# The order of the waits ahead of each instruction, and a slot for each square, in a conditioned two-layer block

**Profiler page.** The page is one execution under the profiler, slowest core; times in us unless marked ns, Lnnn a source line. Parts: engine busy times, 40 slices in busy tenths (PEclk is TensorE's granted clock), DMA queues, the critical chain, the costliest instruction groups (busy, mean ns, idle before and its releaser), DMA issues.

```text
span 78.1 us, 1304 instructions
## 1 busy us (share of the span) xinstructions
PE 71.6 (92%) x281; PEld 36.9 (47%) x281; DVE 63.6 (81%) x188; ACT 56.6 (72%) x177; POOL 44.0 (56%) x54
## 2 busy tenths in 40 slices
PE   4999788898979999999999999999999999999950
PEld 1367546486453544435345444435453445654320
DVE  1095699999999999999998989993899999319560
ACT  4211603798999999999999999999999998700000
POOL 6000078996879999999997999999030120000000
PEclk9999999999999999999999999999999999999997
DMA  1699999999900000033030030070000035602844
GB/s 19 247 436 399 429 396 403 415 402 410 350 27 4 0 0 0 0 134 131 3 138 0 0 134 8 0 262 15 0 0 0 0 134 193 252 25 106 297 162 174
DMA packets 5047, 11.92 MB, mean 153 GB/s; under 512 B 688, under 2 KB 1200, under 8 KB 4912
## 3 DMA queue, kind: packets, MB, share of 16 engines
q1 hardware_dynamic: 4896, 11.33, 37.8%
q10 hardware_dynamic: 144, 0.52, 1.7%
HBM read 7.65 MB, written 4.19 MB: 152 GB/s over the span
## 4 chain that ended last, share of the span: by engine, by line
PE 77%; DVE 10%; issue 5%; ACT 4%; ACTq 0%; DVEq 0%
PE acc L1067 31%; PE acc L1043 29%; PE acc L966 6%; PE acc L1078 4%; DVE bn L644 4%; PE stat L1019 3%; ACT act L461 2%; PE acc L972 1%; DVE act L724 1%; PE acc L1087 1%; ACT h L417 1%; PE beta_ps L1094 1%; DVE stat_in L651 1%; DVE o_sb L777 1%; DVE acc L711 1%
## 5 line engine op out<-in xcount | busy, mean ns | idle before, releaser
L461 ACT ACTIVATE act<-act,cond 128x256 f32<-128x256 f32 x64 | 35.6, 598 | 1.4 <-DVE cond L637 0.5
L1043 PE MATMUL acc<-act,win_sb 128*128 128x512 f32 x56 | 26.2, 602 | 0.0
L1067 PE MATMUL acc<-act,wout_sb 128*128 128x512 f32 x56 | 25.7, 598 | 0.0
L332 POOL TENSOR_TENSOR rstd<-variance,minus_half 128x2 f32<-128x2 f32 (+1 forms) x14 | 10.4, 750 | 16.8 <-DVE variance L696 9.1
L347 POOL TENSOR_TENSOR act<-act,gamma_sb 128x512 f32<-128x512 f32 x13 | 16.4, 1283 | 0.6
L777 DVE SCALAR_TENSOR_TENSOR o_sb<-acc,const_sb,x_sb 128x512 f32<-128x512 f32 (+1 forms) x18 | 12.0, 684 | 4.5 <-PE acc L1067 4.1
L1067 PEld LDWEIGHTS acc<-act,wout_sb 128*128 128x128 f32 x56 | 10.3, 190 | 10.7 <-issue 7.2
L1043 PEld LDWEIGHTS acc<-act,win_sb 128*128 128x128 f32 x56 | 10.0, 190 | 10.8 <-issue 7.6
L485 ACT ACTIVATE squares<-acc,shift 128x256 bf16<-128x256 f32 x32 | 14.7, 467 | 0.1
L765 DVE SCALAR_TENSOR_TENSOR act<-acc,shift,gamma_sb 128x256 f32<-128x256 f32 x32 | 14.4, 475 | 0.0
L772 DVE SCALAR_TENSOR_TENSOR act<-act,rstd,beta_ps 128x512 f32<-128x512 f32 x16 | 11.8, 741 | 0.0
(11 more groups left out here) (67 smaller groups left out, 53.9 us busy)
## 6 DMA issues: line engine op xcount, KB each, us to landing
x_sb<-x_dram SPq DMA_DIRECT2D x7, 512.0 KB, 11.2
out_dram<-o_sb SPq DMA_DIRECT2D x14, 256.0 KB, 2.0
w_sb<-w_dram SPq DMA_DIRECT2D x1, 1024.0 KB, 6.2
wss_sb<-wss_dram SPq DMA_DIRECT2D x1, 768.0 KB, 8.5
x_sb<-x_dram ACTq DMA_DIRECT2D x1, 512.0 KB, 3.9
out_dram<-o_sb SPq DMA_DIRECT2D x4, 128.0 KB, 2.0
w_sb<-w_dram SPq DMA_DIRECT2D x1, 256.0 KB, 4.2
gamma_sb<-gamma_dram SPq DMA_DIRECT2D x1, 256.0 KB, 6.4
```

The lines of the kernel that those rows point to most:

```text
L332: nc.gpsimd.tensor_tensor(rstd[:, i, 0:k], variance[:, i, 0:k], minus_half[:, 0:k], ALU.pow).then_inc(rstd_ready, 1)
L461: return nc.scalar.activation(buf[:, c, b], buf[:, c, b], ACT.Silu, bias=cond[:, 1, c, i:i + 1], scale=cond[:, 0, c, i:i + 1], **kw)
L1043: mm = nc.tensor.matmul(y_slot(p, c)[:].rearrange("p b s -> p (b s)"), win_sb[:, k, c * P:(c + 1) * P], act1[:, p, k].rearrange("p b s -> ...
L1067: mm = nc.tensor.matmul(bank_of(("O", p, c, 0, BP))[:].rearrange("p b s -> p (b s)"), wout_sb[:, k, c * P:(c + 1) * P], act2[:, p, k].rear ...
```

**Starting point.**

| | before |
|---|---|
| median of 3 runs | 79.95 us |
| lowest to highest | 79.87 to 79.97 us |
| span of the profiled execution | 78.1 us |
| TensorE busy | 71.6 us (92%) |
| VectorE busy | 63.6 us (81%) |
| ScalarE busy | 56.6 us (72%) |
| GpSimd busy | 44.0 us (56%) |
| TensorE's share of the chain that ended last | 77% |

**Reference program.**

```python
def _layer_norm(x, gamma, beta, eps=1e-05):
    mean = jnp.mean(x, axis=(-2, -1), keepdims=True)
    var = jnp.mean(jnp.square(x - mean), axis=(-2, -1), keepdims=True)
    return (x - mean) * jax.lax.rsqrt(var + eps) * gamma + beta
...
h = _noise_encoding(t, E)
h = jax.nn.silu(h @ W1 + b1)
h = h @ W2 + b2
scale = (h @ Wsc + bsc)[:, None, :]
shift = (h @ Wsh + bsh)[:, None, :]
out = jax.nn.silu(scale * _layer_norm(x, gamma, beta) + shift)
out = out @ W_in + b_in
out = jax.nn.silu(scale * _layer_norm(out, gamma, beta) + shift)
out = out @ W_out + b_out
return out + x
```

**Change tried.** Three things are done. Where an instruction has several waits, they are reordered: the wait that is expected to be met last is written first, the others after it. Waits for things that are set once (weights, constants, padding) are taken out of the helpers and stand once in the engine's list of instructions, ahead of the first instruction that needs them. The squares, of which only the sums are used, get 32 slots instead of 4, so ScalarE no longer waits for its own earlier squares. Helpers that were never called, empty tables and the unused tile `x_junk` are removed as well. The order of the instructions on each engine is as before.

```diff
 
-N_SQUARES = 4
+N_SQUARES = 4 * NP
 TURN_1 = 6.25
 TURN_2 = 17.0 / 512.0
...
@@ -411,8 +389,8 @@
                 nc.scalar.activation(h0[:], angle[:], ACT.Sin, bias=const_col(COL_PHASE)).then_inc(h0_ready, 1)
 
             def hidden_silu():
+                act.wait_ge(h1_mm, 1)
                 act.wait_ge(pads_set, 1)
-                act.wait_ge(h1_mm, 1)
                 for k in range(KH):
                     nc.scalar.activation(h1[:, k, 0:B], h1_ps[:, 0, k * B:(k + 1) * B], ACT.Silu,
                                          bias=const_col(COL_B1, k)).then_inc(h1_ready, 1)
...
-                if i >= N_SQUARES:
-                    act.wait_ge(squared, i - N_SQUARES + 1)
                 nc.scalar.activation(squares[:, i % N_SQUARES], y_slot(p, c)[:, b], ACT.Square, bias=shift2[:, p, c, b:b + 1],
                                      accum_out=stat_in[:, STAT_OF["vars", p], COL_SQUARES + BP * c + b:COL_SQUARES + BP * c + b + 1]).then_inc(squared, 1)
 
...
             copy_h2_rows()
             copy_cond_rows()
             copy_beta()
+            act.wait_ge(cond_ready, 1)
             activate1(0, 0, 0)
             activate1(0, 0, 1)
...
@@ -505,6 +466,7 @@
             activate1(1, 0, 1)
             activate1(1, 1, 0)
             activate1(1, 1, 1)
+            act.wait_ge(eps_set, 1)
             square2(0, 1, 0)
             square2(0, 0, 0)
...
@@ -625,9 +587,8 @@
                                         ALU.subtract).then_inc(b_in_c_ready, 1)
 
             def add_b2():
+                dve.wait_ge(h2_mm, 1)
                 dve.wait_ge(pads_set, 2)
-                dve.wait_ge(const_in, 16)
-                dve.wait_ge(h2_mm, 1)
                 nc.vector.tensor_tensor(h2[:, :, 0:B], h2_ps[:, 0, 0:KH * B].rearrange("p (k b) -> p k b", k=KH),
                                         const_sb[:, COL_B2:COL_B2 + KH].unsqueeze(2).to_broadcast([P, KH, B]),
                                         ALU.add).then_inc(h2_ready, 1)
...
 
             def aggregate1(p, b):
                 n = GROUP_OF[p]
                 at = COL_MEAN1 + BP * (p - GROUPS[n][0]) + b
-                dve.wait_ge(eps_set, 1)
                 dve.wait_ge(bn_done, count(BN_DONE, (p, b)))
                 nc.vector.bn_aggr(stat_in[:, STAT_OF["mean1", n], at:at + COL_PART_VAR - COL_MEAN1 + 1:COL_PART_VAR - COL_MEAN1],
...
@@ -700,32 +660,31 @@
 
             def weigh_gamma(p, b, c=0, k=C):
                 i = BP * p + b
+                dve.wait_ge(negm1_ready, count(NEGATED, GROUP_OF[p]))
                 if (p, b) in GAMMA_FROM_BANK:
                     dve.wait_ge(gamma_ps_ready, 1)
                     weight = gamma_ps
                 else:
                     dve.wait_ge(gamma_in, 16)
                     weight = gamma_sb
-                dve.wait_ge(negm1_ready, count(NEGATED, GROUP_OF[p]))
                 to = weighed_ps[:, c:c + k] if (p, b) in WEIGHED_IN_BANK else act1[:, p, c:c + k, b]
                 nc.vector.scalar_tensor_tensor(to, x_sb[:, p, b, c:c + k], neg_m1[:, i:i + 1],
                                                weight[:, c:c + k], ALU.add, ALU.mult).then_inc(scaled_dve, 1)
 
             def weigh_beta(p, b, c=0, k=C):
                 i = BP * p + b
+                await_rstd(dve, "1", p)
                 if (p, b) in WEIGHED_IN_BANK:
                     dve.wait_ge(beta_in, 16)
                     weighed, shift = weighed_ps[:, c:c + k], beta_sb[:, c:c + k]
                 else:
                     dve.wait_ge(beta_ps_ready, 1)
                     weighed, shift = act1[:, p, c:c + k, b], beta_ps[:, c:c + k]
-                await_rstd(dve, "1", p)
                 dve.wait_ge(scaled_dve, count(SCALED_DVE, (p, b, c, k)))
                 nc.vector.scalar_tensor_tensor(act1[:, p, c:c + k, b], weighed, rstd_of("1", p, b), shift,
                                                ALU.mult, ALU.add).then_inc(z1_dve, 1)
 
             def add_beta(p, b):
-                dve.wait_ge(beta_ps_ready, 1)
                 dve.wait_ge(scaled_pool, count(SCALED_POOL, (p, b)))
                 if (p, b) in CENTRED_ACT:
...
@@ -816,12 +772,14 @@
             spread1(2, 0)
             bn_stats1(3, 1)
             bn_stats1(3, 0)
+            dve.wait_ge(wsum_ready, C)
             weigh_rowsum0(0)
             aggregate1(3, 0)
             aggregate1(3, 1)
...
@@ -999,21 +957,16 @@
 
             def stats(i):
 
-                stat_bank_free(i)
-                pe.wait_ge(consts_set, 2)
                 for kind, n in STATS[i]:
-                    if kind == "mean1" and summed_by_act(n):
-                        pe.wait_ge(x_summed, count(ACT_SUMS, *[(p, b) for p in GROUPS[n] for b in range(BP)]))
-                    elif kind == "mean1":
+                    if kind == "mean1":
                         pe.wait_ge(part_ready, count(AGGREGATED, *[(p, b) for p in GROUPS[n] for b in range(BP)]))
-                    elif kind == "var1" and summed_by_act(n):
-                        pe.wait_ge(x_spread, count(ACT_SPREADS, *[(p, b) for p in GROUPS[n] for b in range(BP)]))
                     elif kind == "var1":
                         pe.wait_ge(spread_ready, count(SPREADS, *[(n, b) for b in (range(BP) if len(GROUPS[n]) == 1 else (0,))]))
                     elif kind == "mean2":
                         pe.wait_ge(rows_weighed_ready, count(ROWS_WEIGHED, n))
                     else:
                         pe.wait_ge(squared, count(SQUARES, *[(n, c, b) for c in range(C) for b in range(BP)]))
+                stat_bank_free(i)
                 first = min(STAT_COL[kind] for kind, n in STATS[i])
                 last = max(STAT_COL[kind] + (STAT_WIDTH["vars"] if kind == "vars" else width(n) if kind in ("mean1", "var1") else BP) for kind, n in STATS[i])
...
@@ -1035,11 +988,9 @@
 
             def layer1(p, c, k):
 
+                pe.wait_ge(act1_ready, count(ACT1, *[(p, b, k) for b in range(BP)]))
                 if k == 0:
                     bank_free(("Y", p, c, 0, BP))
-                if ("Y", p, c, 0, BP) == PRODUCTS[0][:5] and k == 0:
-                    pe.wait_ge(win_in, 16)
-                pe.wait_ge(act1_ready, count(ACT1, *[(p, b, k) for b in range(BP)]))
                 mm = nc.tensor.matmul(y_slot(p, c)[:].rearrange("p b s -> p (b s)"), win_sb[:, k, c * P:(c + 1) * P],
                                       act1[:, p, k].rearrange("p b s -> p (b s)"), start=(k == 0), stop=(k == C - 1))
...
@@ -1047,11 +998,9 @@
 
             def layer1_half(p, c, b, k):
 
-                if k == 0:
+                pe.wait_ge(act1_ready, count(ACT1, (p, b, k)))
+                if (b, k) == (0, 0):
                     bank_free(("Y", p, c, 0, BP))
-                if ("Y", p, c, 0, BP) == PRODUCTS[0][:5] and (b, k) == (0, 0):
-                    pe.wait_ge(win_in, 16)
-                pe.wait_ge(act1_ready, count(ACT1, (p, b, k)))
                 mm = nc.tensor.matmul(y_slot(p, c)[:, b], win_sb[:, k, c * P:(c + 1) * P], act1[:, p, k, b],
                                       start=(k == 0), stop=(k == C - 1))
...
@@ -1059,11 +1008,9 @@
 
             def layer2(p, c, k):
 
+                pe.wait_ge(act2_ready, count(ACT2, *[(p, b, k) for b in range(BP)]))
                 if k == 0:
                     bank_free(("O", p, c, 0, BP))
-                if k == 0:
-                    pe.wait_ge(wout_in, 16)
-                pe.wait_ge(act2_ready, count(ACT2, *[(p, b, k) for b in range(BP)]))
                 mm = nc.tensor.matmul(bank_of(("O", p, c, 0, BP))[:].rearrange("p b s -> p (b s)"), wout_sb[:, k, c * P:(c + 1) * P],
                                       act2[:, p, k].rearrange("p b s -> p (b s)"), start=(k == 0), stop=(k == C - 1))
...
@@ -1121,6 +1067,7 @@
             mean_of_b_in()
             warm(5)
             hidden1()
+            pe.wait_ge(consts_set, 2)
             stats(0)
             warm(1)
```

More of the change, by code:

```diff
@@ L36 @@
 WEIGHED_IN_BANK = ((0, 0),)
-SUMMED_BY_ACT = ()
 STATS = ((('mean1', 0),), (('var1', 0),), (('mean1', 1),), (('var1', 1),), (('mean1', 2),), (('var1', 2),), (('mean2',
[3 rows of a table removed]
[3 rows of a table added]
 Y_DONE = ((0, 1), (0, 0), (1, 0), (1, 1), (2, 0), (2, 1), (3, 0), (3, 1), (4, 0), (4, 1), (5, 0), (5, 1), (6, 0), (6,
@@ L73 @@
 CENTRED_ACT = ((4, 1), (5, 0), (6, 1))
-ACT_SUMS = ()
-ACT_SPREADS = ()
 ACT1 = ((0, 0, 0), (0, 0, 1), (0, 1, 0), (0, 1, 1), (1, 0, 0), (1, 0, 1), (1, 1, 0), (1, 1, 1), (2, 0, 0), (2, 1, 0),
@@ L92 @@
 Z1_POOL = ((0, 1), (1, 1), (3, 0), (3, 1), (5, 1), (6, 0), (7, 0))
-SENT = ()
-BY_BATCH = ()
 BANK_OF = {product[:5]: product[5] for product in PRODUCTS}
@@ L98 @@
 LEASED = ACCUMULATORS - 1
-SUMMED_BY_DVE = tuple(p for p in range(NP) if p not in SUMMED_BY_ACT)
 STAT_OF = {column: i for i, columns in enumerate(STATS) for column in columns}
@@ L180, in build @@
         rstd = sb("rstd", [P, len(POWERS), 4 * BP])
-        x_junk = sb("x_junk", [P, BP, C, S], BF16)
```

(58 more changed lines are left out.)

**Effect.** Change in run time: -0.6%.

| | before | after |
|---|---|---|
| median | 80.02 us (12 runs) | 79.56 us (12 runs) |
| lowest to highest | 79.87 to 80.47 us | 79.40 to 79.95 us |
| ratio, 95% interval | | 0.994, 0.9919 to 0.996 |
| span of the profiled execution | 78.1 us | 77.7 us |
| instructions in the trace | 1304 | 1187 |

The kernel is 0.46 us faster. Of the 117 instructions that the trace has fewer, 116 are semaphore instructions of the queues: ScalarE has 37 instead of 96, VectorE 36 instead of 67, GpSimd 17 instead of 35, TensorE 66 instead of 74. The other is one record of a filler matmul (a product of zeros that keeps TensorE at work), which the trace lacks: both kernels call 23 of them. The work itself is the same.

A forecast was written before the change was run, and what follows sets the result against it. TensorE was taken to set the time from 22.5 us on, with only the chain before it able to shrink: 79.95 - 0.3 = 79.65 us, and a little more, so 79.6 us, 8 times in 10 between 79.25 and 79.95.

The forecast's parts named there:

- six joins: Before 22.5 us: the Silu, the first activation, about four statistics matmuls and row sums; 0.05 us each, 0.3 us saved.
- a little more: Further gain beyond the 0.3 us if VectorE's short operations also lose issue time; no separate size given.
- The steady part keeps its length: From 22.5 us on TensorE is busy 17.46 of 17.50 us, so this part only moves forward, by 0.3 us.
- The feared loss at the banks: Steady part: nine bank waits of TensorE's weight loads each add 0.05 us, giving 80.1 us; slower by over 0.2%: chance 0.12.

The follow-up runs named there:

- TensorE's waits alone: The kernel before with only TensorE's waits changed: new order, and its waits for things set once taken once; 79.81 us, ratio 0.9971.
- VectorE's waits alone: The kernel before with only VectorE's part of the change to the waits; 79.91 us, ratio 0.9985, inconclusive by the time.

**Why the prediction was right, and which step of it was not.**

**The main cause.** What the change takes off is the semaphore instructions that stood between a late signal and the instruction that needs it. With the order of the waits changed and every wait kept, the kernel took 79.56 us, as the whole change does, against 80.01 before; with the waits for things set once taken out, 32 slots for the squares and the old order kept, it took 79.56 us as well. With four met waits added to each aggregate of VectorE (the short operation that sums up a pair's statistics) it took 79.70 us when all stood behind the late wait and 80.12 us when two stood ahead of it, the number being the same. Where the time is gained is shown for the whole change: 0.30 of the 0.41 us by which the output comes earlier in its trace are there when the full stretch opens, which is the part from 22.5 us on where TensorE shows no idle time. For the order alone it is not: its one profiled execution had 0.10 of its 0.27 us at that point.

**The way of the waits: right.** The prediction read that the wait written first rides on its instruction and the others go ahead of it on the queue, and that writing the late one first saves 0.05 to 0.07 us at a join, a place where one engine's instruction waits for another's. The traces show the first, and 0.05 us for the second at the first Silu. In the kernel before, lines 415, 475 and 650, each the wait written last ahead of its instruction, are semaphore instructions of the queues, once, 32 and 16 times, of 0.02 us each; lines 414 and 649, written ahead of 415 and 650, are none. In the kernel after, the two waits of the first Silu have changed places: now the one for the padding (line 393) stands on ScalarE's queue, at 5.9 us, and the Silu starts 0.04 us after the matmul instead of 0.09. ScalarE's 0.02 us on its queue and 0.05 us of issue, which lay between that matmul and the Silu before, are both gone from there. Where the wait is the only one, the chain of the kernel before has no piece of a queue between the matmul and VectorE's variance:

```profile
9.47 0.33 PE stat L1019 x2
9.80 0.02 issue
9.82 0.16 DVE variance L696
```

**The sum: right in size, wrong in its terms, so the agreement is in part luck.** The prediction put six joins of 0.05 us before 22.5 us, 0.3 us in all, and moved the full stretch by that. The stretch did start 0.30 us earlier (22.54 to 22.24 us). But two of the six, the Silu and the first activation, bring little: in the kernel after, VectorE's chain is held at 14.34 us by the arrival of the third pair of x. With the order alone changed VectorE was idle 0.15 us for that transfer, with TensorE's waits alone 0.21 us; there the gain of the part before it is lost. What brought the 0.30 us came after it: VectorE did the same work from the third pair's statistics to the fifth's in 4.86 us instead of 5.13, and the statistics matmul that opens the full stretch came 0.10 us after the squares instead of 0.25. That one join gave three times what the prediction allowed for it, and not by the order: with the order alone it stayed at 0.25 us, and with the waits for things set once taken out and the old order kept it came to 0.10. The two gains do not simply add up, because ScalarE's squares, in between, started only 0.12 us earlier (20.36 to 20.24), right behind ScalarE's own activations. The squares ended 0.15 us earlier (22.29 to 22.14), and the matmul's join added 0.15: that is the 0.30. The prediction had VectorE's short operations as "a little more"; they lead to one half of it.

**The steady part keeps its length: nearly.** The prediction held that the part from 22.5 us on, where TensorE sets the time, keeps its length. It became 0.11 us shorter. One join in it is open: the statistics matmul at 61 us waits for ScalarE's last square, and the next product starts 0.36 us after that square in the three profiled kernels with TensorE's old order and 0.29 to 0.30 us after it in the five with the new one. So ScalarE sets the time there as well; it is busy for all 18.00 us from 40 to 58 us, before and after.

**ScalarE's waits for its own squares: no cost shown, not tried alone.** Ahead of its 32 squares ScalarE was idle for 0.1 us in all in the kernel before. It was busy 17.34 of 17.50 us from 22.5 us on before, and 17.36 after, with 59 semaphore instructions fewer over the kernel; and the order alone, which keeps the 4 slots, took 79.56 us.

**The feared loss at the banks: absent.** That the wait for a PSUM bank, now apart from its matmul, would cost 0.05 us nine times did not come about: TensorE was busy for 17.50 of 17.50 us from 22.5 to 40 us, and the part from the opening matmul to the output became shorter.

**What stays open.** TensorE's waits alone gave 79.81 us (ratio 0.9971, 0.9953 to 0.9988), VectorE's alone 79.91 (0.9985, 0.9964 to 1.0006, so not clear of none). Their medians leave 0.16 of the 0.46 us, which ScalarE's and GpSimd's waits may hold, or the spread of the runs; neither engine was tried alone. What makes that spread, 0.55 us from the lowest to the highest of the 12 runs after the change, was not tried either.

**What to carry to other kernels.**

Where an instruction has several waits, write first the one that is met last, and take a wait for something that is set once out of helpers that are called often: by the time of this kernel either does it (79.56 us each), and both together bring no more (79.56 us). At a single join they can differ: at the statistics matmul, where two late signals meet, one of them stood on the queue in the old order and in the new, and only a wait less made it shorter (0.25 us after the squares with the order alone, 0.10 us with the waits for things set once taken out). Look for the places where it counts by the queue's own pieces on the chain (a 0.02 to 0.05 us row of the sequencer and 0.05 us of issue ahead of a short operation), and not by the number of waits. Before adding up joins, look whether a transfer holds the chain behind them: here VectorE was idle for it for 0.15 us with the order alone and 0.21 us with TensorE's waits alone, and what had been gained ahead of it was waited away.

**What the runs showed that was not expected.**

- A second semaphore instruction costs TensorE more than VectorE: the statistics matmul that opens the full stretch came 0.25 us after the squares in the three kernels where two stood ahead of it, and 0.10 to 0.12 us in the five where one did, whichever of the two late waits rode on the matmul; on VectorE the step is 0.045 us for each aggregate (0.09 us for two).
- Reordering and removing are not two gains: 79.56 us with either alone, and 79.56 us with both.
- The first 14 us of the kernel vary from run to run. Five filler matmuls of 512 columns at 5 us took between 1.24 and 2.04 us in the profiled executions. In the shortest they follow one another every 0.21 to 0.22 us, in the longest every 0.43 us after the first; most of the eight fillers ahead of them, from 1.17 us on, stand 0.43 us apart in every profiled execution. The granted clock from 4 to 8 us reads 1.00 in both, and what sets the pace was not shown. The longest is the kernel with VectorE's waits alone: its third pair's statistics started at 14.74 us, in the other seven between 14.25 and 14.49. A difference of 0.1 us between two kernels is lost in that, while the steps behind it in the trace agree within 0.02 us.
